# Expert weights fetched by POOL's indirect transfers instead of SyncE's plain ones

### What is the reference?

```python
logits = jnp.dot(x, Wr) + br
top_v, top_i = jax.lax.top_k(jax.nn.sigmoid(logits), K)            # K = 8 of E = 32
top_w = top_v / (jnp.sum(top_v, axis=-1, keepdims=True) + 1e-09)
w_full = jnp.zeros((T, e_total)).at[jnp.arange(T)[:, None], top_i].set(top_w)
shared = jnp.dot(silu(jnp.dot(x, Wg_s) + bg_s) * (jnp.dot(x, Wu_s) + bu_s), Wd_s) + bd_s
gate = silu(jnp.einsum('th,ehi->eti', x, Wg) + bg[:, None, :])     # H = 256, I = 128
up = jnp.einsum('th,ehi->eti', x, Wu) + bu[:, None, :]
down = jnp.einsum('eti,eih->eth', gate * up, Wd) + bd[:, None, :]
routed = jnp.einsum('te,eth->th', w_full, down)
x = x + gb * (shared + routed)
```

### Which lines change?

The weights' tile is now fetched by an indirect transfer that POOL issues: `wexp` is seen as a list of 33 x 128 rows, and a column of row numbers, one for each partition, says which rows go into the tile. The column is copied into a tile of its own (`ex_row`) from a table made once by iota. The call waits, as SyncE's did, until the buffer's former expert is done, and stands in POOL's program ahead of the split of the same tile. The share rows stay with SyncE, with semaphores of their own; ScalarE now waits for the weights alone, VectorE for the share alone.

```diff
--- before.py
+++ after.py
@@ -1252,6 +1252,8 @@
         hid_hi = [sb(f"ex_hidhi{i}", [P, T], F32R) for i in range(2)]
         hid_lo = [sb(f"ex_hidlo{i}", [P, T], F32R) for i in range(2)]
         wT = sb("ex_wT", [EA, BLK])
+        rows_of = sb("ex_rows_of", [P, EA], mybir.dt.int32)
+        row = [sb(f"ex_row{j}", [P, 1], mybir.dt.int32) for j in range(EPT)]
         x1 = sb("ex_x1", [P, HALVES * TT, D])
         gb = sb("ex_gb", [P, HALVES, D])
         scaled = sb("ex_scaled", [P, HALVES * TT, D])
@@ -1259,8 +1261,10 @@
         p_o = [ps(f"ex_po{i}") for i in range(4)]
         p_g = [ps(f"ex_pg{i}") for i in range(2)]
         p_u = [ps(f"ex_pu{i}") for i in range(2)]
+        rows_made, row_set, row_settled = sem("ex_rows_made"), sem("ex_row_set"), sem("ex_row_settled")
         bd_in, h_in, wT_in, res_in = sem("ex_bd_in"), sem("ex_h_in"), sem("ex_wT_in"), sem("ex_res_in")
         w_in = [sem(f"ex_w_in{j}") for j in range(EPT)]
+        share_in = [sem(f"ex_share_in{j}") for j in range(EPT)]
         w_rounded, w_split, h_split = sem("ex_w_rounded"), sem("ex_w_split"), sem("ex_h_split")
         gate_made, up_made, started, summed = (sem("ex_gate_made"), sem("ex_up_made"), sem("ex_started"),
                                                sem("ex_summed"))
@@ -1271,15 +1275,14 @@
         @block.sync
         def _(sp):
             credit(sp, [w_rounded, w_split, h_split, gate_made, up_made, started, summed, silued, steps, rounded,
-                        split, scale_done, out_ready], w_in + [h_in, wT_in, res_in, out_stored])
+                        split, scale_done, out_ready, row_set], share_in + [h_in, wT_in, res_in, out_stored])
             sp.dma_start(bd[:, :], d["bd"]).then_inc(bd_in, 16)
 
             def load_weights(x, j):
 
                 e, blk = x % EA, x // EA % NBLK
-                sp.dma_start(raw[j][:, :], d["wexp"][bass.ds(e, 1)].squeeze(0)).then_inc(w_in[j], 16)
                 sp.dma_start(share[j][:, :], d["wT"][bass.ds(e, 1)].squeeze(0)[bass.ds(blk * BLK, BLK)]
-                             .partition_broadcast(P)).then_inc(w_in[j], 16)
+                             .partition_broadcast(P)).then_inc(share_in[j], 16)
 
             def load_hidden(blk):
                 sp.dma_start(h_raw[:, :, :].rearrange("p (h c) t -> p h (c t)", c=DC),
@@ -1320,7 +1323,8 @@
             sp.wait_ge(h_in, dma_at(NBLK + 1))
             sp.wait_ge(wT_in, dma_at(NBLK + 1))
             for j in range(EPT):
-                sp.wait_ge(w_in[j], dma_at(2 * (NBLK * TURNS + 1)))
+                sp.wait_ge(share_in[j], dma_at(NBLK * TURNS + 1))
+                sp.wait_ge(w_in[j], 16 * (NBLK * TURNS + (j < 2)))
 
         @block.gpsimd
         def _(pool):
@@ -1338,6 +1342,20 @@
                 nc.gpsimd.tensor_tensor(w_lo[j][:, :], raw[j][:, 0:WCOLS], w_hi[j][:, :].bitcast(F32),
                                         ALU.subtract).then_inc(w_split, 1)
 
+            def gather_weights(x, j):
+
+                pool.wait_ge(steps, at(4 * x - 8))
+                nc.gpsimd.tensor_copy(row[j][:, :], rows_of[:, bass.ds(x % EA, 1)]).then_inc(row_set, 1)
+                pool.wait_ge(row_set, at(x + 1))
+                pool.sem_inc(row_settled, 1)
+                nc.gpsimd.indirect_dma_start(raw[j][:, :], None, d["wexp"].rearrange("e p n -> (e p) n"),
+                                             bass.IndirectOffsetOnAxis(ap=row[j][:, :], axis=0))\
+                    .then_inc(w_in[j], 16)
+
+            nc.gpsimd.iota(rows_of[:, :], [[P, EA]], 0, 1).then_inc(rows_made, 1)
+            pool.wait_ge(rows_made, 1)
+            for j in range(2):
+                gather_weights(j, j)
             split_hidden(0)
             for j in range(2):
                 split_weights(j, j)
@@ -1347,6 +1365,7 @@
                 split_hidden(blk + 1)
                 with pool.Fori(0, TURNS) as turn:
                     for j in range(EPT):
+                        gather_weights(blk * EA + turn * EPT + j + 2, (j + 2) % EPT)
                         split_weights(blk * EA + turn * EPT + j + 2, (j + 2) % EPT)
                 pool.wait_ge(res_in, dma_at(3 * blk + 3))
                 pool.wait_ge(out_stored, dma_at(4 * blk))
@@ -1360,7 +1379,7 @@
         def _(act):
             def round_weights(x, j, turns):
 
-                act.wait_ge(w_in[j], dma_at(2 * turns))
+                act.wait_ge(w_in[j], 16 * turns)
                 act.wait_ge(summed, at(2 * x - 4))
                 nc.scalar.activation(w_hi[j][:, :], raw[j][:, 0:WCOLS], ACT.Copy).then_inc(w_rounded, 1)
 
@@ -1396,7 +1415,7 @@
                             nc.vector.scalar_tensor_tensor(out=gated[h][:, :], in0=p_u[h][:, :],
                                                            scalar=raw[j][:, WCOLS + 1:WCOLS + 2], in1=silu[h][:, :],
                                                            op0=ALU.add, op1=ALU.mult).then_inc(steps, 1)
-                            dve.wait_ge(w_in[j], dma_at(2 * (blk * TURNS + turn + 1)))
+                            dve.wait_ge(share_in[j], dma_at(blk * TURNS + turn + 1))
                             dve.wait_ge(split, at(n - 1))
                             dve.wait_ge(steps, at(2 * n + 1))
                             nc.vector.tensor_tensor(hid[h][:, :], gated[h][:, :], share[j][:, h * T:(h + 1) * T],
```

### Where does the old version spend its time?

One profiled execution on the slowest core, in us unless ns is written; L12 is line 12 of the kernel. 1 busy time (PEld: TensorE's weight loads), 2 busy tenths in 40 slices (PEclk: granted clock), 3 DMA queues, 4 the chain that ended last, 5 costly groups with the idle time before them and its releaser, 6 DMA issues. The chain is left out here.

```text
span 6581.2 us, 108583 instructions
## 1 busy us (share of the span) xinstructions
PE 5999.4 (91%) x31326; PEld 4233.5 (64%) x31326; DVE 3380.5 (51%) x6637; ACT 2617.2 (40%) x4210; POOL 1655.6 (25%) x1436
## 2 busy tenths in 40 slices
PE   5446999999999999999999966799999999999999
PEld 3343555555555555555555555688888888888888
DVE  3333555555555555555555557555555555555555
ACT  1112444444444444444444411244444444444444
POOL 0002222222222222222222212222222222222222
PEclk7777999999999999999999967799999999999999
DMA  4556777777777777777777743333333333333333
GB/s 112 170 173 213 243 240 242 239 240 239 239 240 239 240 241 238 239 238 239 239 239 241 240 139 113 130 106 120 108 122 106 122 122 106 122 106 120 108 117 112
DMA packets 787841, 1185.51 MB, mean 180 GB/s; under 512 B 46352, under 2 KB 629297, under 8 KB 787692
## 3 DMA queue, kind: packets, MB, share of 16 engines
q1 hardware_dynamic: 513084, 912.41, 44.5%
q10 hardware_dynamic: 274736, 272.86, 12.5%
HBM read 808.88 MB, written 376.25 MB: 180 GB/s over the span
## 5 line engine op out<-in xcount | busy, mean ns | idle before, releaser
L720 ACT ACTIVATE at_probs<-at_scores,at_negmax 128x512 f32<-128x512 f32 x1030 | 743.5, 722 | 1757.0 <-DVE at_negmax L783 1754.9
L783 DVE CUSTOM_DVE_ANT_0 at_scores<-at_bS,at_CS 128x512 f32<-128x512 f32 x1030 | 708.6, 688 | 1297.8 <-PE at_bS L839 1284.4
L875 PE MATMUL at_bX<-at_probsT,at_val 128*32 128x512 f32 (+1 forms) x2048 | 1062.1, 600 | 58.7 <-ACT at_probsT L728 55.0
L839 PE MATMUL at_bS<-at_ident,at_PS 128*128 128x128 f32 x6692 | 1022.1, 291 | 0.0
L839 PEld LDWEIGHTS at_bS<-at_ident,at_PS 128*128 128x128 f32 x6692 | 825.7, 191 | 251.3 <-issue 251.3
L1338 POOL TENSOR_TENSOR ex_wlo<-ex_raw,ex_whi 128x768 fp32r<-128x768 f32 x266 | 492.6, 1853 | 1676.7 <-ACT ex_whi L1365 1676.7
L1381 ACT ACTIVATE ex_hidhi<-ex_hid 128x512 fp32r<-128x512 f32 x528 | 334.0, 633 | 1080.6 <-DVE ex_hid L1402 1060.4
L1396 DVE SCALAR_TENSOR_TENSOR ex_gated<-ex_pu,ex_raw,ex_silu 128x512 f32<-128x512 f32 x528 | 396.6, 751 | 702.8 <-ACT ex_silu L1377 491.9
L834 PEld LDWEIGHTS at_bS<-at_st 64*128 64x128 f32 x1030 | 188.5, 183 | 872.0 <-issue 638.0
L685 POOL TENSOR_TENSOR at_CS<-at_CS,at_tri_val 128x384 f32<-128x384 f32 x259 | 258.5, 998 | 1847.4 <-DMA at_CS<-scrC 1847.3
L1442 PE MATMUL ex_po<-ex_whi,ex_hidhi 128*128 128x256 f32 x2112 | 607.6, 288 | 17.7 <-DVE ex_hidlo L1405 16.4
(11 more groups left out here) (169 smaller groups left out, 8954.5 us busy)
## 6 DMA issues: line engine op xcount, KB each, us to landing
at_CS<-scrC SPq DMA_DIRECT2D x259, 768.0 KB, 4.5
at_PS<-scrP SPq DMA_DIRECT2D x259, 768.0 KB, 6.6
ex_share<-wT SPq DMA_DIRECT2D x267, 512.0 KB, 4.2
scrC<-at_genC ACTq DMA_DIRECT2D x260, 512.0 KB, 3.0
scrP<-at_genP ACTq DMA_DIRECT2D x260, 512.0 KB, 4.1
ex_raw<-in_wexp SPq DMA_DIRECT2D x267, 385.0 KB, 3.1
at_st<-stack SPq DMA_DIRECT2D x260, 192.0 KB, 5.3
at_tab<-tabs SPq DMA_DIRECT2D x260, 128.0 KB, 6.2
```

What stands on the lines that cost most here:

```text
L720: nc.scalar.activation(probs[t % 2][:, :], scores[t % 2][:, :], ACT.Exp, bias=negmax[:, qb:qb + 1], scale=-1.0).then_inc(exped, 1)
L783: nc.vector.tensor_tensor_reduce(out=scores[t % 2][:, :], in0=b_S[t % 2][:, :], in1=CS[n % HPT][:, col(qb, 0):col(qb, T)], scale=-SCALE, s ...
L839: mm = nc.tensor.matmul(b_S[t % 2][:, kb * P:(kb + 1) * P], PS[n % HPT][:, c:c + P], ident[:, :], start=False, stop=True, skip_group_check ...
L875: nc.tensor.matmul(b_X[n // 2][r:r + rows, :], val[n // 2][:, kb, DKS * (n % 2):DKS * (n % 2) + rows], probsT[n % 2][:, kb, :], start=kb = ...
```

### What were the times without the change?

| what | value |
|---|---|
| median time | 6585.55 us |
| the profiled execution: span | 6581.2 us |
| its experts' stage | from about 4200 us to the end |
| PE, DVE, ACT, POOL busy, whole span | 91%, 51%, 40%, 25% |
| PE busy in the 600 us from 5000 on | 589.47 us, granted clock 0.99 |
| DMA share, GB/s in the same stretch | 0.34, 115 |
| ex_raw transfers: number, KB, us from issue to landing (median) | 267, 385.0, 3.1 |
| ex_share transfers: the same | 267, 512.0, 4.2 |
| POOL ex_wlo waiting for ACT ex_whi (4100 to 6500) | 1624.1 us in 241 times |
| ACT ex_whi waiting for a DMA | 227.1 us in 192 times |
| PEld ex_pg waiting on "issue" | 48.4 us in 8 times |

### Faster or slower?

Run time went up by 2.6%.

The changed kernel took 6750.15 us (2 runs, 6743.89 to 6756.4) against 6585.55 us: a ratio of 1.0255 with a 95% interval of 1.0238 to 1.0271. The profiled execution spans 6742.1 us, 160.9 us more than the one before (6581.2).

What follows compares the result with a forecast made beforehand. The prediction took the experts' stage, about 2,370 us with TensorE busy 98%, to have little slack for late weight tiles. It summed 6585.55 + 104 (block starts) + 50 (inside blocks) = 6740 us, range 6660 to 6890.

Steps and rivals of the forecast that it cites:

- The block's start: At each block's third tile: POOL gathers only after splitting the hidden tile, rounding 20.5 us later, 13 us net, 8 blocks, 104 us.
- Inside a block: In the experts' steady state: the new load path costs -0.4 to +0.6 us, say +0.2 for each of about 256 experts, 50 us.
- 1.5 to 2.5 us: In steady state: estimated cost of small copy, two semaphore steps and 128 row descriptors, on top of the 3.1 us landing.
- a longer path is paid nearly in full: In steady state: the landing already sits in a loop, so each tenth of a microsecond more costs nearly that much.
- Freeing ScalarE from the share: In steady state: the new path drops ScalarE's wait for the share transfer, issued 0.70 us after the weights.
- The other side: Strongest opposing case: steady-state gather lands within 4.3 us, winning 0.4 us per expert; block starts cost 10 us each; 6565 us.

### Why was the prediction right, and where its reasons were thinner than its sum?

The prediction was 6740 us in a range of 6660 to 6890; measured were 6750.15. The main cause of the outcome, shown: at the start of each of the 8 blocks POOL comes to the third tile's gather only after its residual add and the split of the hidden tile, and ScalarE, VectorE and TensorE stand behind that tile. Four laps there take 58.3 us instead of 45.3, 104 us of the 161 between the profiled spans. With the gather one place earlier in POOL's program they fell to 51.95 us. With plain transfers from SyncE, and only the third tile held back to the same moment, they rose from 45.9 to 56.9. That edit also put each share ahead of its weights, which by itself left the block starts at 45.2. So at a block's start it is the place in an in-order program that costs, and most of it comes with plain transfers too.

**The block's start: 20.5 us late, 13 us net, 104 us in all.** This term held, the lateness and what is given back. The lap from the second tile's rounding to the third's rose by 19.6 us (11.5 to 31.1, mean of the 8 blocks). The lap behind it fell by 6.7 us (15.5 to 8.7), since the fourth tile had been late before, when ScalarE waited 5.42 us for its transfers. These are ScalarE's roundings of the fourth tile in one block, the first from the kernel before, the second from the changed one:

```profile
4823.34 0.84 ACT L1365 ACTIVATE ex_whi<-ex_raw 128x768 fp32r<-128x768 f32 x1 [5.42 <-DMA ex_share<-wT]
...
4871.36 0.84 ACT L1384 ACTIVATE ex_whi<-ex_raw 128x768 fp32r<-128x768 f32 x1 [1.83 <-DMA ex_raw<-in_wexp,ex_row]
```

With the gather one place earlier it is the fourth tile that comes behind POOL's work, and 6.6 us a block stay.

**Inside a block: +0.2 us for each of 256 experts, 50 us.** The size was right, 0.233 us on 232 laps, 54 us, in part by luck. The prediction set the new path, from the load's issue to the rounding, at the old landing of 3.1 us plus 1.5 to 2.5 us, an estimate that rests on no row. Against 5.06 us before that is -0.46 to +0.54 us, and +0.2 was picked from its upper half without a reason. Its other step, that a longer path is paid nearly in full, held. In 198 experts inside blocks the path from the `ex_hid` that frees the buffer to the rounding took 5.30 us before and 5.50 after, as means. From that rounding to the end of the next expert's second `ex_hid`, where the next buffer comes free, it took 3.33 us in both. The two together are the lap, 8.62 and 8.84 us. What lies in the path the prediction had only half right:

- Freeing ScalarE from the share was worth less than the 0.70 us between the two issues. With each engine waiting for its own transfer alone, and all else as before, the median path fell from 5.30 to 4.88 us and the laps from 8.599 to 8.441. The DMA waits inside blocks vanished, the rounding then starts right behind ScalarE's instruction before it, and the kernel took 0.9888 of the time before.
- The weights lose their head start. In the changed kernel SyncE issues the share at once while POOL is still preparing, so the weights run into 512 KB of share. Swapping the two issues on SyncE raised the landing from 3.0 to 4.4 us and the laps from 8.441 to 8.730. In the kernel with the gather one place earlier, holding the share back behind the gather lowered the landing from 4.2 to 3.9 us and the laps from 8.890 to 8.535. The prediction hadn't named this.
- POOL's own path is long: 1.19 us (median) from the end of `ex_hid` to the gather's start, where SyncE before needed 0.21 us to its issue (`ex_hid` ended at 5001.39, the issue came at 5001.60). The estimate of 1.5 to 2.5 us on top of the old landing holds: 1.19 - 0.21 + 4.1 - 3.1 = 2.0 us. Of this about 0.2 is the share's, since with the share held back, and the gather alone on the engines, the same sum is 1.20 - 0.21 + 3.9 - 3.1 = 1.8. Copying the row numbers one tile ahead didn't shorten the path.

**How far the split can be trusted.** On one chip, the changed kernel with the row numbers copied ahead (laps of 8.838 us, block starts of 57.40, so nearly those of the changed kernel) took 6733.49 us, and plain transfers with separate semaphores 6546.97. Of these 186.5 us, 92 lie in the laps inside blocks (232 x 0.397) and 92 at the block starts (8 x 11.53). What the separate semaphores give back against the kernel before is less certain: 37 us by the laps inside blocks, which join traces taken apart from each other, but 73 us by the two medians on that one chip. There the kernel with the row numbers ahead is only 1.0174 of the kernel before, where the changed kernel measured 1.0255. The kernel before was not traced on that chip, so the reason stays open, and how much slower the change is may depend on the chip.

On the issuing path, the Trainium skill (DMA: Bandwidth & Descriptors, "Latency and other measured facts") puts the first byte of a transfer issued in software from POOL at about 1 us and that of SyncE's at about 0.6. The traces time the landing and not the first byte; they agree in direction, with medians of 3.9 us for the gather alone on the engines and 3.0 for the plain transfer issued first.

**The other side** (a gather that lands within 4.3 us in steady state and so wins back 0.4 us for each expert, block starts of 10 us, 6565 us) didn't happen: the path is 5.41 us from `ex_hid`, the landing 4.1 from the gather's start, and that start comes 1.0 us later than SyncE's issue did. Its two figures don't fit each other either, as 4.3 against 5.06 us is 0.7 us. A small gain was near at hand all the same: the gather with the share held back behind it, and one place earlier in POOL's program, took 0.9965 of the time before. No kernel with a gather came down to the plain transfers with separate semaphores, 0.9888.

**TensorE's clock** wasn't in the sum. In the hole TensorE stood 18.97 us and the granted clock fell to the lower level (0.50 of 2.4 GHz is 1.2). These are the stages of 10 us (busy time of PE, PEld, DVE, ACT and POOL, granted clock, DMA share, GB/s):

```profile
4844.00:4854.00 10.00, 4.53 (x25) 3.61 (x24) 0.00 (x0) 0.00 (x0) 3.08 (x3) 0.92 0.83 292
4854.00:4864.00 10.00, 0.00 (x0) 0.00 (x0) 0.00 (x0) 1.39 (x2) 5.37 (x4) 0.50 0.15 45
4864.00:4874.00 10.00, 6.50 (x23) 5.75 (x24) 4.50 (x6) 3.40 (x6) 4.38 (x4) 0.55 0.27 92
4874.00:4884.00 10.00, 10.00 (x61) 8.85 (x60) 5.08 (x8) 3.38 (x5) 2.88 (x4) 1.00 0.29 92
```

TensorE came back at 4867.50. Its 12 down matmuls then took 2.70 us, to 4870.20, where the next 12, at the upper level, took 1.31 (4874.26 to 4875.57). But the kernel before has such a stretch at its block starts too:

```profile
4820.00:4830.00 10.00, 5.58 (x22) 4.53 (x21) 3.78 (x3) 2.73 (x4) 7.42 (x3) 0.67 0.33 115
```

Over the experts' stage the clock stood at the lower level for 80 us before and 173 after, but TensorE's busy time in these stretches was 58 and 55 us. So the clock doesn't explain the 13.0 us a block: most of the added time at the lower level fell into the hole itself.

### What carries over to other kernels?

A transfer issued by a working engine goes out when that engine's program comes to it: before moving one, look at where the program does something long (here at the seams between blocks) and ask which tile is due then. When two transfers start together, issue first the one that somebody waits for first, and hold each wait to the one transfer it needs; the second alone was worth 1.1% here. An address list computed ahead saved nothing here: the gather started 0.30 us sooner and took 0.30 us longer.

### What did the runs show of the hardware beyond that?

The gather on POOL took 0.99 us where VectorE stood still (at 4858.73), 1.14 where it overlapped `ex_hidlo` on VectorE by 0.27 us (4800.79, `ex_hidlo` from 4800.37 to 4801.06), and 1.44 where it overlapped it by 0.58 us (5007.62, with the row numbers ahead). A copy of one column took 0.18 us, and 0.61 us where it ran into `ex_hid` on VectorE (5009.07). The overlap and the time rise together over nearly all gathers of these two kernels. With 0.3 us of overlap (254 of the changed kernel's) they took 1.13 to 1.15 us, and with 0.6 us (254 of the kernel with the row numbers ahead) 1.43 to 1.45. Without any they took a median of 0.99 us, 0.97 to 1.22 (10 and 12 of them). No run varied the overlap on purpose. The Trainium skill (SBUF — State Buffer, "SBUF: two separate sides") says that POOL can't write a transfer's descriptors while VectorE holds the port pair that the two share. It counts among the operations that take this pair those with two inputs in SBUF, where POOL's reads SBUF too. `ex_hidlo` has two such inputs, `ex_hid` and `ex_hidhi`, and the gather reads `ex_row`; these durations agree with it, as far as they go.

The kernel before took 6585.55, 6620.42 and 6643.08 us in three comparisons, the last two on different chips. Its rounding waits for a DMA 192 times in the 264 laps. Why the times differ wasn't looked into.
